# TensorE's signals outside the expert tiles come from a drain instruction instead of from the last matmul

## The chip, the core and the metric

The kernel runs on one core of one Trainium2 chip. The metric is the device time in microseconds (us) of one execution, without a profiler; lower is better. Besides that time there is one execution recorded by the hardware profiler, from which all rows below are taken. The core's engines are TensorE (PE in the rows, PEld for its weight loads, PEq or PEldq for its sequencer), VectorE (DVE), ScalarE (ACT), GpSimd (POOL) and SyncE (SP), which issues DMAs. They run their own instruction streams and meet only through semaphores.

## The reference

The input is `x` of 4 sequences x 1024 tokens x 128 channels, float32. Three residual steps follow one another:

```
x = x + 0.5 * moe(layernorm(x))      # 8 experts, 2 per token, hidden size 512
x = x + lru(layernorm(x))            # complex diagonal recurrence over the 1024 tokens
x = x + 0.5 * moe(layernorm(x))      # the same weights as the first

def moe(x):                          # router, top 2, softmax over the two
    val, idx = top_k(x @ router_w.T + router_b, 2)
    outs = [ (silu(h1) * h2) @ w2.T + b2  for each expert, h1, h2 = split(x @ w1.T + b1) ]
    return sum over the 2 chosen experts of softmax(val) * outs

def lru(x):                          # state s of 128 complex numbers for each sequence
    s[t] = Lambda * s[t-1] + (gamma * B) @ x[t]
    y[t] = Re(C @ s[t]) + D * x[t]
```

## The kernel before

Each sequence is one group g (0 to 3) of 1024 tokens, held as 8 blocks of 128 tokens. `f` is 0 for the first MoE and 1 for the second. The order on each engine is written out by hand, and every meeting of two engines is a semaphore.

There are four stretches. **Routing of the first MoE** (0 to 101 us of the profiled execution): for each group ScalarE normalises the tokens (L472, `xn`), TensorE transposes them in two halves of four blocks (`transpose_rows`, L1143), ScalarE copies each half out of the bank (L486, `xnt`), TensorE multiplies by the router's weights (`logits`, L1156), VectorE picks two experts per token (L737 to L748, `oh`), and TensorE counts the place of each token behind the earlier ones (`rank`, L1175 to L1180), from which VectorE makes slots (L768 to L778) that GpSimd uses to send the rows to memory (L417). At the end TensorE counts the tokens of each expert (L1168) and turns VectorE's list of tiles into a row (`tile_row_of`, L1185). VectorE and ScalarE split the weights into two float16 parts meanwhile (L517, L518, L825).

**Expert tiles of the first MoE** (101 to 301 us): 39 tiles of 256 rows, with `up` (L1274 to L1276), activation on ScalarE and VectorE (L551, L559, L1063, L1069) and `down` (L1288 to L1296). Their semaphores are untouched by the change.

**The recurrence and the second routing** (301 to 422 us): `lru_matrices` (L1211 to L1218) makes matrices, then the groups run through a loop on TensorE whose body is, for group g: `bu(g+1)` (L1231, input of the states), `cx(g+1, True)` (L1250, the part of the output that comes from the tokens), `transpose_rows` and `logits` of the second MoE for group g, `cx(g+1, False)` (L1254, the part that comes from the states, in two halves q = 0 and 1 with a signal each), `rank(1, g)`, and `transpose_rows` of the recurrence for group g+2. VectorE does the scan (`recurrence`, L962 to L979), adds the result (L986), and takes the statistics for the next normalisation (L687 to L711).

**Expert tiles of the second MoE** (422 to 633 us), with the routing of the last group put between tiles: `transpose_rows` behind tile 0, `logits` behind step 2, `rank` (with the count, L1168) behind step 5, `tile_row_of` behind step 10. The outputs are added and stored behind it (633 to 663 us).

TensorE's semaphores that the change touches, with who waits for them: `s_tr` (24 signals, from L1143; ScalarE's copies L486, and ScalarE's next normalisation), `s_logit` (8, L1156; VectorE's L737, GpSimd's pause, ScalarE's next copy), `s_rank` (8, L1180; VectorE's L768, GpSimd's pause), `s_cnt` (3, L1168; VectorE's L791), `s_listed` (3, L1185; VectorE's L814), `s_btr` (3, L1211 and L1218; ScalarE's L598 and L600), `s_bu` (4, L1231; VectorE's L962) and `s_cx` (8, L1254; VectorE's L986). That is 61 signals.

Of the kernel before, what the change touches and what calls it, by code (L numbers as in the profile page):

```python
# [13 lines left out]
P = 128  # L14
# [34 lines left out]
CHUNK = 4  # L49
# [5 lines left out]
def macaron_block(nc, x, nu_log, theta_log, b_re, b_im, c_re_t, c_im_t, d_vec, gamma_log,  # L55
                  router_t, router_b, w1_t, b1_t, w2_t, b2, out):
    ctx = ExitStack()
    with ctx:
# [1073 lines left out]
        def _(pe):  # L1132
            T = nc.tensor

            def transpose_rows(n):

                for c in range(2):
                    pe.wait_ge(s_xn, 2 * n + c + 1)
                    if n >= 1:

                        pe.wait_ge(s_xnt, 2 * (n - 1) + c + 1)
                    for j in range(4):
                        ins = T.transpose(t_ps[c][:, j * P:(j + 1) * P], xn[:, n % 2, 4 * c + j, :], ident[:, :])  # L1143
                    ins.then_inc(s_tr, 1)

            def logits(f, g):
                n, q = number["ffn", f, g], f * BATCH + g
                if q >= 1:

                    pe.wait_ge(s_oh, q)  # L1150
                for t in range(GT):
                    if t == 0:
                        pe.wait_ge(s_xnt, 2 * n + (2 if (f, g) == (1, LATE) else 1))
                    if t == GT // 2:
                        pe.wait_ge(s_xnt, 2 * n + 2)
                    ins = T.matmul(logit_bank(f, g)[:, t * NE:(t + 1) * NE], xnt[:, 2, t * P:(t + 1) * P], rwt[:, :],  # L1156
                                   start=True, stop=True)
                ins.then_inc(s_logit, 1)

            def rank(f, g):  # L1160
# [5 lines left out]
                if n is not None:  # L1166
                    pe.wait_ge(s_lg, q + 1)
                    T.matmul(count_bank(n)[:, 0:(g + 1) * NE], ones16[:, :],  # L1168
                             seen[:, f, 1:g + 2, :].rearrange("p g e -> p (g e)"),
                             start=True, stop=True).then_inc(s_cnt, 1)  # L1170
                if q >= 1:
# [4 lines left out]
                for t in range(GT - 1):  # L1176
# [3 lines left out]
                T.matmul(ranks, ones16[:, :], seen[:, f, g, :].unsqueeze(1).to_broadcast([P, GT, NE]),  # L1180
                         start=False, stop=True).then_inc(s_rank, 1)

            def tile_row_of(n):
                pe.wait_ge(s_entry, n + 1)
                T.matmul(list_row(n), entry[:, :], ident[:, 0:NTILE], start=True, stop=True).then_inc(s_listed, 1)  # L1185

# [17 lines left out]
            def lru_matrices():  # L1204
# [4 lines left out]
                for i in range(2):  # L1209
                    for k in range(CHUNK):  # L1210
                        ins = T.transpose(y_ps[i][:, k * P:(k + 1) * P], b_pow[:, i, k, :], ident[:, :])  # L1211
                    ins.then_inc(s_btr, 1)
                for k in range(CHUNK):
# [3 lines left out]
                    T.matmul(o, b_pow[:, 0, 0, :], c_pow[:, 0, k, :], start=(k > 0), stop=False)  # L1217
                    ins = T.matmul(o, b_pow[:, 1, 0, :], c_pow[:, 1, k, :], start=False, stop=True)  # L1218
                ins.then_inc(s_btr, 1)

            def bu(g):
# [7 lines left out]
                for i in range(2):  # L1229
                    for j in range(CHUNK):  # L1230
                        ins = T.matmul(up_ps[i][:, 0:NC], bt_pow[:, i, CHUNK - 1 - j, :], tokens[:, j, :, :],  # L1231
                                       start=(j == 0), stop=(j == CHUNK - 1))
                ins.then_inc(s_bu, 1)

            def cx(g, from_tokens):
# [8 lines left out]
                for q in range(CQ):  # L1244
                    for j in range(CHUNK):
# [6 lines left out]
                        else:  # L1252
                            for i in range(2):
                                ins = T.matmul(o, states[:, g % 2, i, q:q + CQ * (P - 1) + 1:CQ],  # L1254
                                               c_pow[:, i, j + 1, :], start=False,
                                               stop=(j == CHUNK - 1 and i == 1))
                    if not from_tokens:
                        ins.then_inc(s_cx, 1)

# [130 lines left out]
```

## Time and profile before

| | us |
|---|---|
| median of 3 runs without the profiler | 562.7 (562.64 to 563.27) |
| the profiled execution: span from its first to its last instruction | 662.6 |
| routing of the first MoE, in the profiled execution | 0 to 101 |
| expert tiles of the first MoE | 101 to 301 |
| recurrence and second routing | 301 to 422 |
| expert tiles of the second MoE | 422 to 633 |
| last outputs | 633 to 663 |

No other time of the profiled execution is given than its span. It is 99.9 us longer than the median without the profiler. A group of the profile names the line and the engine, what is written and read, how often, and the mean time of one. A wait tells which engine sat idle before which line, and whose signal ended it; `remote` stands where the semaphore moved at a time that fits no recorded end of an instruction, and `issue` where no signal fits. A matmul's start is recorded, its end is modelled. A float32 matmul stands as two records, a float32 transpose as one.

### The profile page before, as it was taken

The numbers are of one execution on the slowest core, as the hardware profiler recorded it, in microseconds if no ns is written. First come the engines' busy times: TensorE is split into PE (matmuls) and PEld (weight loads), VectorE is DVE, ScalarE is ACT, GpSimd is POOL, SyncE is SP. The second block draws the span as 40 slices with busy tenths as digits, with TensorE's granted clock in tenths as the row PEclk, the third lists the DMA queues.
The fourth block names the chain that finished last, engine by engine and source line by source line (L and its number), as shares of the span: only waits on it lengthen the run. The fifth ranks groups of instructions, "written<-read, shape, count | busy, mean of one in ns | idle before, by whom it ended". The sixth has DMA issues, their size and how long they took to land.

```text
span 662.6 us, 15921 instructions
## 1 busy us (share of the span) xinstructions
PE 481.3 (73%) x4657; PEld 412.2 (62%) x4657; DVE 425.0 (64%) x1368; ACT 350.1 (53%) x797; POOL 284.6 (43%) x307
## 2 busy tenths in 40 slices
PE   7740008777699999998688777387945999999920
PEld 4530007556589899885587766266823998989920
DVE  8840387445478898772998772556823777767725
ACT  5871225445367777772506533075613677777820
POOL 1477600655655444453000574715465444444540
PEclk9555558987989999999697896679776999999975
DMA  8241132433223232204300111213222333333128
GB/s 288 73 145 48 48 104 43 89 84 74 66 58 73 63 57 59 63 27 142 114 0 1 34 46 36 65 34 76 54 78 77 71 68 68 60 62 61 46 72 309
DMA packets 94563, 50.27 MB, mean 76 GB/s; under 512 B 81902, under 2 KB 84720, under 8 KB 94484
## 3 DMA queue, kind: packets, MB, share of 16 engines
q1 hardware_dynamic: 85396, 32.31, 20.6%
q0 software_dynamic: 9088, 16.94, 8.1%
q8 instruction: 45, 0.74, 0.5%
q14 instruction: 34, 0.28, 0.2%
HBM read 17.25 MB, written 23.24 MB: 61 GB/s over the span
## 4 chain that ended last, share of the span: by engine, by line
PE 47%; issue 30%; DVE 9%; DMA 4%; ACT 4%; SPq 2%; another core or an unknown queue 1%; POOL 1%; POOLq 0%; DVEq 0%; ACTq 0%
PE bank L1276 10%; PE bank L1274 10%; PE bank L1275 10%; PE bank L1296 5%; PE bank L1294 5%; PE bank L1295 5%; DMA yin<-y 3%; PE bank L1288 1%; DVE w1l L825 1%; DVE xres L948 1%; ACT wst L551 1%; DVE wst L1063 1%; DVE bn L996 1%; ACT xn L472 1%
## 5 line engine op out<-in xcount | busy, mean ns | idle before, releaser
L435 POOL DMA_INDIRECT y<-yout,meta x156 | 154.0, 987 | 212.5 <-ACT yout L569 153.2
L1063 DVE SCALAR_TENSOR_TENSOR wst<-bank,bias,wst 128x256 f32<-128x256 f32 x312 | 146.5, 479 | 118.3 <-ACT wst L551 99.9
L1274 PE MATMUL bank<-xt_t,w1h 128*128 128x256 f16 x624 | 177.6, 285 | 27.2 <-DVE w2l L825 15.6
L417 POOL DMA_INDIRECT rows<-rows,slot_i x128 | 128.6, 1004 | 142.2 <-DVE slot_i L778 81.6
L551 ACT ACTIVATE wst<-bank,bias 128x256 f32<-128x256 f32 x312 | 141.5, 477 | 87.2 <-remote 64.2
L1276 PE MATMUL bank<-xt_t,w1l 128*128 128x256 f16 x624 | 177.3, 284 | 6.9 <-issue 6.9
L1275 PE MATMUL bank<-xt_t,w1h 128*128 128x256 f16 x624 | 177.4, 284 | 5.0 <-issue 5.0
L1294 PE MATMUL bank<-w2h,wst 128*128 x624 | 125.9, 224 | 8.1 <-issue 6.8
L1296 PE MATMUL bank<-w2h,wst 128*128 x624 | 124.0, 223 | 8.9 <-issue 8.8
L1295 PE MATMUL bank<-w2l,wst 128*128 x624 | 123.8, 223 | 6.9 <-issue 6.9
L1069 DVE TENSOR_TENSOR wst<-wst 128x512 f16<-128x512 f32 x156 | 107.6, 690 | 11.5 <-ACT wst L559 7.2
L559 ACT CAST wst<-wst 128x512 f16<-128x512 f32 x156 | 96.5, 619 | 29.2 <-DVE wst L1063 19.8
L1274 PEld LDWEIGHTS bank<-xt_t,w1h 128*128 x624 | 63.6, 102 | 35.3 <-issue 28.8
L1276 PEld LDWEIGHTS bank<-xt_t,w1l 128*128 x624 | 63.6, 102 | 18.8 <-issue 9.3
L1294 PEld LDWEIGHTS bank<-w2h,wst 128*128 128x128 f16 x624 | 62.2, 100 | 18.8 <-issue 14.5
L472 ACT ACTIVATE xn<-xres,shift,rstd 128x128 f32<-128x128 f32 x96 | 38.2, 481 | 64.3 <-DVE shift L711 42.1
L1275 PEld LDWEIGHTS bank<-xt_t,w1h 128*128 x624 | 63.5, 102 | 13.1 <-issue 8.0
L1295 PEld LDWEIGHTS bank<-w2l,wst 128*128 128x128 f16 x624 | 62.3, 100 | 11.3 <-issue 8.7
L1296 PEld LDWEIGHTS bank<-w2h,wst 128*128 128x128 f16 x624 | 62.4, 100 | 9.8 <-issue 9.6
L569 ACT ACTIVATE yout<-bank,meta 128x128 f32<-128x128 f32 x156 | 48.4, 363 | 28.3 <-remote 24.2
L948 DVE TENSOR_TENSOR xres<-xres,yin 128x1024 f32<-128x1024 f32 x16 | 19.6, 1224 | 27.8 <-DMA yin<-y 27.3
L1143 PE MATMUL bank<-ident,xn 128*128 128x128 f32 x96 | 20.3, 353 | 18.7 <-ACT xn L472 10.6
(205 smaller groups left out, 522.4 us busy)
## 6 DMA issues: line engine op xcount, KB each, us to landing
yin<-y SPq DMA_DIRECT2D x16, 512.0 KB, 4.6
wst<-in_w_t SPq DMA_DIRECT2D x8, 512.0 KB, 5.8
y<-yout,meta POOLq DMA_INDIRECT x156
rows<-padrow SPq DMA_DIRECT2D x18, 130.0 KB
xres<-in_x SPq DMA_DIRECT2D x8, 256.0 KB, 5.4
wst<-in_w_t SPq DMA_DIRECT2D x8, 256.0 KB, 6.8
rows<-rows,slot_i POOLq DMA_INDIRECT x128
out<-xres SPq DMA_DIRECT2D x4, 512.0 KB, 6.7
```

The costliest lines, as they stand in the source:

```text
L417: pool.indirect_dma_start(out=rows_dram[f], out_offset=bass.IndirectOffsetOnAxis(ap=slot_i[:, k, f, g, t:t + 1], axis=0), in_=rows[:, k, g ...
L435: pool.indirect_dma_start(out=y_dram[f], out_offset=bass.IndirectOffsetOnAxis(ap=meta_i[:, t % METAS, r, 0:1], axis=0), in_=yout[:, t % OU ...
L551: nc.scalar.activation(gate[:, j, :], up_ps[j][:, 0:SLOT], ACT.Silu, scale=1.0 / WS, bias=bias[:, t % STEP, j:j + 1]).then_inc(s_gate[j], 1)
L559: nc.scalar.copy(acth[:, t % BUFS, 2 * half:2 * half + 2, :], act[:, 2 * half:2 * half + 2, :]).then_inc(s_acth[half], 1)
L1063: V.scalar_tensor_tensor(act[:, j, :], up_ps[j][:, SLOT:], bias[:, t % STEP, HB + j:HB + j + 1], gate[:, j, :], ALU.add, ALU.mult).then_in ...
L1069: V.tensor_tensor(actl[:, t % BUFS, h2, :], act[:, h2, :], acth[:, t % BUFS, h2, :], ALU.subtract).then_inc(s_actl[half], 1)
L1274: T.matmul(o, w1h[:, bass.ds(at, P)], xt_t[:, t % STEP, 0, :], start=True, stop=False)
L1275: T.matmul(o, w1h[:, bass.ds(at, P)], xt_t[:, t % STEP, 1, :], start=False, stop=False)
L1276: ins = T.matmul(o, w1l[:, bass.ds(at, P)], xt_t[:, t % STEP, 0, :], start=False, stop=True)
L1294: T.matmul(o, acth[:, t % BUFS, c, rs], w2h[:, bass.ds(at, P)], start=False, stop=False)
L1295: T.matmul(o, acth[:, t % BUFS, c, rs], w2l[:, bass.ds(at, P)], start=False, stop=False)
L1296: ins = T.matmul(o, actl[:, t % BUFS, c, rs], w2h[:, bass.ds(at, P)], start=False, stop=(c == HB - 1 and r == 1))
```

## The change

In `transpose_rows`, `logits`, `rank` (both signals), `tile_row_of`, `lru_matrices` (all three signals), `bu` and `cx`, the last matmul no longer increments the semaphore. Behind it stands a new instruction, a drain of TensorE, and that one increments the semaphore. A drain completes when TensorE has nothing left in work; instructions behind it on TensorE come after it. There are 61 of them. All matmuls stay, in the same order and number, and so do all waits; nothing changes in the program of another engine. `up` and `down` of the expert tiles keep the signal on the matmul.

```
 transpose_rows:
                     for j in range(4):
-                        ins = T.transpose(t_ps[c][:, j * P:(j + 1) * P], xn[:, n % 2, 4 * c + j, :], ident[:, :])
-                    ins.then_inc(s_tr, 1)
+                        T.transpose(t_ps[c][:, j * P:(j + 1) * P], xn[:, n % 2, 4 * c + j, :], ident[:, :])
+                    pe.drain().then_inc(s_tr, 1)
 logits:
-                    ins = T.matmul(logit_bank(f, g)[:, t * NE:(t + 1) * NE], xnt[:, 2, t * P:(t + 1) * P], rwt[:, :],
-                                   start=True, stop=True)
-                ins.then_inc(s_logit, 1)
+                    T.matmul(logit_bank(f, g)[:, t * NE:(t + 1) * NE], xnt[:, 2, t * P:(t + 1) * P], rwt[:, :],
+                             start=True, stop=True)
+                pe.drain().then_inc(s_logit, 1)
 rank:
-                             start=True, stop=True).then_inc(s_cnt, 1)
+                             start=True, stop=True)
+                    pe.drain().then_inc(s_cnt, 1)
...
-                         start=False, stop=True).then_inc(s_rank, 1)
+                         start=False, stop=True)
+                pe.drain().then_inc(s_rank, 1)
 tile_row_of:
-                T.matmul(list_row(n), entry[:, :], ident[:, 0:NTILE], start=True, stop=True).then_inc(s_listed, 1)
+                T.matmul(list_row(n), entry[:, :], ident[:, 0:NTILE], start=True, stop=True)
+                pe.drain().then_inc(s_listed, 1)
 lru_matrices (twice in the loop of L1211, once behind L1218):
-                    ins.then_inc(s_btr, 1)
+                    pe.drain().then_inc(s_btr, 1)
 bu:
-                ins.then_inc(s_bu, 1)
+                pe.drain().then_inc(s_bu, 1)
 cx:
                     if not from_tokens:
-                        ins.then_inc(s_cx, 1)
+                        pe.drain().then_inc(s_cx, 1)
```

## Rows read from the trace of the kernel before

**Rows 1.** Busy time of each engine by stretch, granted clock, DMA share and GB/s.
```profile
core 0: us, PE busy (x) PEld busy (x) DVE busy (x) ACT busy (x) POOL busy (x), PEclk, DMA share, GB/s
0.00:101.00 101.00, 31.57 (x161) 23.31 (x161) 58.51 (x286) 46.65 (x75) 45.07 (x65) 0.57 0.37 117
301.00:422.00 121.00, 89.69 (x556) 77.11 (x554) 85.95 (x373) 42.23 (x86) 36.38 (x37) 0.83 0.17 55
422.00:633.00 211.00, 182.72 (x1974) 157.82 (x1974) 130.94 (x310) 132.91 (x322) 101.03 (x103) 0.89 0.28 62
```

**Rows 2.** Waits of ScalarE and VectorE: who, for whom, us, times, longest.
```profile
ACT wst L551 <- remote: 64.2, 34, 9.9
ACT yout L569 <- remote: 24.2, 22, 4.8
ACT xnt L486 <- remote: 11.3, 4, 4.0
ACT k_lag L600 <- remote: 3.4, 1, 3.4
DVE lg L737 <- remote: 23.1, 2, 20.2
DVE slotf L768 <- remote: 6.1, 2, 4.8
DVE count_i L791 <- remote: 3.5, 1, 3.5
```

**Rows 3.** Timeline from 364 us: start, length, engine, line; idle before.
```profile
365.28 4.63 PE L1250 MATMUL bank<-k_lag,xnt 128*128 128x128 f32 x40
369.74 1.04 PE L1143 MATMUL bank<-ident,xn 128*128 128x128 f32 x8
373.64 1.07 ACT L486 COPY xnt<-bank 128x512 f32<-128x512 f32 x2 [3.95 <-remote]
```

**Rows 4.** Timeline around 360 us, weight loads among them.
```profile
358.92 0.88 PE L1254 MATMUL bank<-c_pow,states 128*128 128x128 f32 x6
...
359.63 0.19 PE L1175 MATMUL bank<-oh,before 128*128 128x64 f16 x1
...
359.83 0.69 DVE L986 TENSOR_TENSOR xres<-xres,bank 128x512 f32<-128x512 f32 x1 [1.29 <-PE bank L1254]
359.84 0.19 PE L1180 MATMUL bank<-seen,ones 128*128 128x64 f16 x1
...
359.87 1.07 PE L1143 MATMUL bank<-ident,xn 128*128 128x128 f32 x8
...
360.60 1.07 ACT L486 COPY xnt<-bank 128x512 f32<-128x512 f32 x2 [1.25 <-PE bank L1143]
361.72 0.30 PEld L1231 LDWEIGHTS bank<-xnt,bt_pow 128*128 128x128 f32 x2 [1.02 <-ACT xnt L486]
361.72 0.48 PE L1231 MATMUL bank<-xnt,bt_pow 128*128 128x256 f32 x1 [0.78 <-ACT xnt L486]
```

**Rows 5.** The records of L1231 from 361.6 to 365.5 us: minimum, median, maximum ns.
```profile
L1231 PE MATMUL bank<-xnt,bt_pow x16: 379/379/483, 361.7 to 365.1; 128*128 128x256 f32 x16
```

**Rows 6.** The drains that end each engine's program, from 633 us: ns, start.
```profile
L58 PEldq DRAIN  x1: 782/782/782, 633.9 to 633.9; - x1
L58 ACTq DRAIN  x1: 606/606/606, 634.8 to 634.8; - x1
```

**Rows 7.** TensorE's last matmul and ScalarE's last work, in the timeline.
```profile
634.16 0.22 PE L1296 MATMUL bank<-w2h,wst 128*128 x1
634.73 0.62 ACT L569 ACTIVATE yout<-bank,meta 128x128 f32<-128x128 f32 x2 [1.58 <-PE bank L1296]
```

**Rows 8.** The drain at TensorE's program start, where nothing was in work.
```profile
L1380 PEldq DRAIN  x1: 8/8/8, 0.3 to 0.3; - x1
```

**Rows 9.** Start of the first routing, in the timeline.
```profile
22.38 0.21 PE L1180 MATMUL bank<-seen,ones 128*128 128x64 f16 x1
22.41 3.56 PE L1156 MATMUL bank<-rwt,xnt 128*128 128x8 f32 x16
22.63 0.22 DVE L768 TENSOR_TENSOR slotf<-bank,rev_f 128x64 f32<-128x64 f32 x1
...
26.00 0.22 DVE L737 TENSOR_TENSOR lg<-bank,rbb 128x64 f32<-128x64 f32 x1 [0.95 <-PE bank L1156]
```

**Rows 10.** The recurrence's start, where TensorE waits, in the timeline.
```profile
329.46 4.63 PE L1250 MATMUL bank<-k_lag,xnt 128*128 128x128 f32 x40
335.67 4.04 PE L1254 MATMUL bank<-c_pow,states 128*128 128x128 f32 x32 [1.58 <-DVE states L979]
```

**Rows 11.** The half ahead of 350 us, where the second routing starts.
```profile
348.76 0.66 PE L1143 MATMUL bank<-ident,xn 128*128 128x128 f32 x4 [1.13 <-ACT xn L472]
```

More of the change, by code:

```diff
@@ L1210, in lru_matrices @@
                     for k in range(CHUNK):
-                        ins = T.transpose(y_ps[i][:, k * P:(k + 1) * P], b_pow[:, i, k, :], ident[:, :])
-                    ins.then_inc(s_btr, 1)
+                        T.transpose(y_ps[i][:, k * P:(k + 1) * P], b_pow[:, i, k, :], ident[:, :])
+                    pe.drain().then_inc(s_btr, 1)
                 for k in range(CHUNK):
@@ L1217, in lru_matrices @@
                     T.matmul(o, b_pow[:, 0, 0, :], c_pow[:, 0, k, :], start=(k > 0), stop=False)
-                    ins = T.matmul(o, b_pow[:, 1, 0, :], c_pow[:, 1, k, :], start=False, stop=True)
-                ins.then_inc(s_btr, 1)
+                    T.matmul(o, b_pow[:, 1, 0, :], c_pow[:, 1, k, :], start=False, stop=True)
+                pe.drain().then_inc(s_btr, 1)
             def bu(g):
@@ L1230, in bu @@
                     for j in range(CHUNK):
-                        ins = T.matmul(up_ps[i][:, 0:NC], bt_pow[:, i, CHUNK - 1 - j, :], tokens[:, j, :, :],
-                                       start=(j == 0), stop=(j == CHUNK - 1))
-                ins.then_inc(s_bu, 1)
+                        T.matmul(up_ps[i][:, 0:NC], bt_pow[:, i, CHUNK - 1 - j, :], tokens[:, j, :, :],
+                                 start=(j == 0), stop=(j == CHUNK - 1))
+                pe.drain().then_inc(s_bu, 1)
             def cx(g, from_tokens):
@@ L1253, in cx @@
                             for i in range(2):
-                                ins = T.matmul(o, states[:, g % 2, i, q:q + CQ * (P - 1) + 1:CQ],
-                                               c_pow[:, i, j + 1, :], start=False,
-                                               stop=(j == CHUNK - 1 and i == 1))
+                                T.matmul(o, states[:, g % 2, i, q:q + CQ * (P - 1) + 1:CQ],
+                                         c_pow[:, i, j + 1, :], start=False,
+                                         stop=(j == CHUNK - 1 and i == 1))
                     if not from_tokens:
-                        ins.then_inc(s_cx, 1)
+                        pe.drain().then_inc(s_cx, 1)
             def expert_of(f, t):
```

## Prediction

> **What bounds the kernel now.** I read the busy times by stretch first. TensorE's share is small in the first routing (31.57 of 101 us), where VectorE has the most work, but it is the busiest engine in the recurrence (89.69 of 121 us, VectorE 85.95) and in the second expert tiles (182.72 of 211 us) [rows 1]. The first expert tiles hold no edited instruction. Then I read the waits. ScalarE and VectorE wait 64.2 + 24.2 + 11.3 + 3.4 + 23.1 + 6.1 + 3.5 = 135.8 us in total for TensorE signals whose time fits no recorded end: the matmuls stand finished in the trace and their semaphore moves later [rows 2]. One case: the transposes end at 369.74 + 1.04 = 370.78 us, and ScalarE's copy starts at 373.64, after 3.95 us of idleness [rows 3]. The profiled span is 99.9 us longer than the median (662.6 against 562.7), and these waits are the only thing in the trace large enough to make that. So I take most of them for something that the run without the profiler doesn't have, and ask what the edited signals cost where no such lateness stands. The sum is therefore a difference, made on the undisturbed pieces of the profiled execution and added to the median.
>
> Last I read the timeline of the recurrence for who waits for whom. In one round of the loop TensorE goes through transposes, bu, cx from tokens, transposes, logits, cx from states, rank, and waits only for ScalarE's copies in between. From 359.63 to 359.87 us three lines follow each other without a gap: L1175 starts at 359.63 while L1254 ends at 358.92 + 0.88 = 359.80, and L1143 starts at 359.87 while L1180 ends at 359.84 + 0.19 = 360.03 [rows 4]. TensorE is the chain there; VectorE waits 1.29 us for L1254 and ScalarE 1.25 us for L1143 [rows 4].
>
> **What a drain removes.** It takes the increment off 61 matmuls. The increment costs TensorE nothing that shows: eight transposes with one increment in their middle take 1.04 us, and 40 records of L1250 with none take 4.63 us; less one record's pipeline of about 0.27 us that is 0.110 and 0.112 us a record [rows 3]. So no gain is booked.
>
> The Trainium skill has a rule by which that would be a gain (page "TensorE: Matmul & The Clock Gate", section "The cost: per-tile semaphore tail"): increments of concurrent small tiles serialise, at about 26 ns each. By it 61 increments fewer would be an estimate of 1.6 us less. The rows just named don't bear it out, and each drain still makes one increment.
>
> **What a drain adds, where TensorE has work behind it (price b).** (1) The overlap of one piece with the next is lost: 359.80 - 359.63 = 0.17 and 360.03 - 359.87 = 0.16 us [rows 4]. (2) The next piece's first weights can't be loaded ahead. The first record of bu, which came after a wait, took 483 ns, the others 379 ns [rows 4, 5]: 0.10 us. (3) The drain itself and the restart of the instruction stream. The trace has three drains. With nothing in work TensorE's takes 8 ns [rows 8]. ScalarE's last ends at about 634.8 + 0.606 = 635.4 us, its last work at 634.73 + 0.62 = 635.35: some 0.05 us [rows 6, 7]. TensorE's last ends at 633.9 + 0.782 = 634.7, its last matmul's modelled end is 634.16 + 0.22 = 634.38: about 0.3 us. But ScalarE, which waited 1.58 us for that matmul's own signal, went on at 634.73 too [rows 6, 7], so signal and drain came together there. I take 0.08 us for this part. Together b = 0.17 + 0.10 + 0.08 = 0.35 us. Its ends are 0.16 (the overlap alone) and 0.6 us (0.17 + 0.10 + 0.3 and a little).
>
> **What it adds for who waits (price d).** The signal comes d after the matmul's would have: 0.05 us by ScalarE's drain, between 0 and 0.3 by TensorE's own [rows 6, 7]. I take 0.05.
>
> The Trainium skill (page "PSUM — Partial Sum Buffer", section "Engine vs sequencer instructions") speaks against this change: put the increment on the producing matmul, and on a drain only where a barrier by itself is wanted, since a drain waits until the engine is fully idle. By that TensorE pays for each of them, as in the sum; were a drain no more than the 8 ns of the idle engine, the sum below would be near zero.
>
> **Where they lie.** First routing, 18 drains: TensorE mostly waits for others, which covers them. Exposed are the signal of rank, for which VectorE's L768 starts 0.04 us after L1180's end, and the logits behind it, for which VectorE waits 0.95 us [rows 9]: one b (rank's drain ahead of the logits) and with the count of the experts three d. Matrices, 3 drains: nothing, since TensorE then has idle products and waits for outputs from memory. Recurrence up to 348.76 us: TensorE waits 1.58 us for the states and 1.13 us for `xn` [rows 10, 11], each behind at most three drains (3 x 0.35 = 1.05 us): nothing, but that slack is then used up.
>
> From 348.76 us on each drain counts. To the transposes of the next round (369.74): transposes before logits, logits before cx, between the halves of cx, cx before rank, rank before transposes, bu before cx: 6 b. ScalarE's copies need the first half's signal (1 d), and the second half comes late by b, against 0.19 us of slack behind the first copy: about 0.13 us more. The next round is the same but for the logits, which wait for the first copy anyway: 5 b, 2 d and 0.33 us. The last piece, up to the list of tiles, has logits, the halves of cx, the count and the rank: 4 b, 2 d and 0.25 us. VectorE and ScalarE run beside this on their own chain (L986, statistics, normalisation), which only carries the first 3 b of a round, so it stays behind TensorE's. Second expert tiles: transposes, logits, count, rank and list each stand in a stream in which TensorE has work behind it: 5 b.
>
> **Sum.** 1 + 6 + 5 + 4 + 5 = 21 b = 7.35 us; 3 + 1 + 2 + 2 = 8 d = 0.40 us; 0.13 + 0.33 + 0.25 = 0.7 us. Together 8.4 us: 562.7 + 8.4 = 571.1 us. With the lower ends 21 x 0.16 + 0.3 = 3.7 us, so 566.4; with the upper ends 21 x 0.6 + 8 x 0.3 + 1.4 = 16.4 us, so 579.1.
>
> **Rivals.**
> Hidden. The drains cost, but ScalarE's copies and VectorE's chain set the pace of the recurrence once no signal is late, and the tiles' buffers absorb the rest. For it: VectorE is busy 85.95 us in that stretch against TensorE's 89.69 [rows 1]. Against it: the rows without a gap around 360 us [rows 4]. It would give 562.7 to 563.8 us, say 563.2. Chance 0.13.
> Late signals are real. This one ends faster. If part of the lateness also happens without the profiler, and a signal sent by the sequencer escapes it, the drains save it. At most 135.8 - 99.9 = 36 us of the waits can be real; the edited signals have 47.4 of the 135.8 us (all of them but L551 and L569) [rows 2], so 36 x 47.4 / 135.8 = 12.6 us, less the 8.4 us above: 4.2 us faster, 558.5 us. It decides from 0.4 us of saved lateness for each of the 21 exposed places. Against it: at the program's end the drain came no earlier than the matmul's own late signal [rows 6, 7]. Chance 0.08.
> The clock. The gaps come where TensorE's granted clock already switches between its two levels, 1.2 and 2.4 GHz (mean 0.83 of full in the recurrence) [rows 1]. If it spent a further tenth of the 89.69 us at the low level, that alone would be some 9 us: 580 us. The gaps are short beside the waits that are there already. Chance 0.05.
>
> **How the numbers follow.** Forecast 0.74 (slower, 566.4 to 579.1), clock 0.05 (slower), hidden 0.13 (same), late signals 0.08 (faster). Within 0.2% of the median, 1.1 us, is about what a measurement of this kernel can't tell from no change. So slower 0.79, same 0.13, faster 0.08. The predicted time is the likeliest case's, 571.1 us. For 8 times in 10 the range takes the forecast's whole span but its thinnest end and reaches down into the hidden case: 563.4 to 578.0 us.
>
> **What would show it.** In the profile after, TensorE should show 61 more drains; behind each in the recurrence the next weight load should start 0.2 us or more after the last matmul's end less its overlap, so that L1175 no longer starts before L1254's modelled end, but some 0.2 us behind it. The start of L986 behind L1254 should move by 0.1 us or less. The rounds of the loop should be some 2 us longer wherever no signal is late. I would be wrong if those gaps stand in the trace and the time doesn't move (hidden), if the drains' signals come early where the matmuls' came late (late signals), or if a drain holds TensorE for well over 0.6 us.

## The result and the profile after

| | median, us | all runs, us |
|---|---|---|
| before | 562.99 | 562.64 to 563.70 (4) |
| after | 569.12 | 563.88 to 571.47 (4) |

After / before is 1.0095, with a 95% interval of 1.0058 to 1.0131: 6.1 us slower than before, against the 8.4 us that were forecast (571.1 us, range 563.4 to 578.0). The profiled execution of the kernel after has a span of 566.5 us and took 568.23 us as a run.

The profiled execution of the kernel before (span 662.6 us) is no fair partner for that of the kernel after, since it holds 135.8 us of waits for late signals [rows 2]. The first experiment below, `e_none`, is the kernel before in all that it executes; its profile (span 560.6 us) has no such waits, and I compare with that. Its line numbers are 7 to 10 higher than those of the kernel after: transposes L1153 for L1143, logits L1166 for L1156, rank L1185 to L1190 for L1176 to L1181, `bu` L1241 for L1234, cx from tokens L1260 for L1253, cx from states L1264 for L1257, up products L1284 to L1286 for L1277 to L1279. The other experiment kernels are numbered like `e_none`, or one to three lines off.

Waits of the kernel after (engine, line, for whom: us, times, longest). Where [rows 2] had "remote", the untouched signals of the tiles (L551) now come from a matmul by name, and the changed ones from TensorE's sequencer (PEq), at the line of the drain:

```profile
ACT wst L551 <- PE bank L1279: 46.4, 64, 6.4
PE bank L1277 <- DMA xt_t<-rows: 21.3, 14, 5.3
ACT xnt L486 <- PEq L1144: 12.2, 13, 3.0
DVE xres L986 <- PEq L1261: 3.0, 2, 2.2
```

The stretches from the first expert tile to the matrices, from there to the first tile of the second stage, and from there to the last matmul, first of the kernel after, then of `e_none`. These answer to [rows 1], with bounds at the same instructions in both kernels:

```profile
core 0: us, PE busy (x) PEld busy (x) DVE busy (x) ACT busy (x) POOL busy (x), PEclk, DMA share, GB/s
66.58:247.92 181.34, 168.20 (x1950) 151.50 (x1951) 140.29 (x392) 131.22 (x313) 116.16 (x112) 0.96 0.34 75
247.92:359.31 111.39, 89.31 (x561) 73.08 (x561) 86.42 (x376) 43.31 (x86) 37.40 (x38) 0.88 0.18 60
359.31:538.36 179.05, 169.82 (x1986) 152.25 (x1986) 130.30 (x307) 138.05 (x322) 107.17 (x105) 0.98 0.35 73
```

```profile
66.81:248.96 182.15, 167.61 (x1951) 149.06 (x1951) 139.39 (x392) 130.11 (x313) 115.11 (x112) 0.97 0.34 74
248.96:351.46 102.50, 80.20 (x561) 68.93 (x561) 85.53 (x373) 42.59 (x86) 33.30 (x34) 0.91 0.19 62
351.46:531.38 179.92, 169.26 (x1986) 151.73 (x1986) 130.34 (x310) 138.85 (x322) 111.52 (x109) 0.98 0.35 74
```

The whole difference stands in the middle line: 111.39 against 102.50 us, 8.9 us more. All the rest is slightly shorter than in `e_none` (first routing 66.58 against 66.81 us, tiles 0.8 and 0.9 us shorter, tail 28.14 against 29.20 us), which leaves 5.9 us between the two spans. These are single executions; among the experiments below the middle stretch is 7.5 to 7.7 us longer than in `e_none` with the same 37 drains in it (`e_recurrence`, `e_all`), and 5.3 us in `e_drain_behind`.

What a drain does to TensorE stands in the timeline of the kernel after, at the end of one round of the loop. It answers to [rows 4]; columns: start, length, engine, line, idle before.

```profile
305.82 1.00 PE L1257 MATMUL bank<-c_pow,states 128*128 128x128 f32 x7
306.88 0.69 DVE L986 TENSOR_TENSOR xres<-xres,bank 128x512 f32<-128x512 f32 x1 [0.80 <-PEq L1261]
307.03 0.10 PEld L1176 LDWEIGHTS bank<-oh,before 128*128 128x128 f16 x1 [0.40 <-issue]
307.06 0.19 PE L1176 MATMUL bank<-oh,before 128*128 128x64 f16 x1 [0.23 <-issue]
...
307.26 0.19 PE L1181 MATMUL bank<-seen,ones 128*128 128x64 f16 x1
...
307.68 0.63 PE L1143 MATMUL bank<-ident,xn 128*128 128x128 f32 x4 [0.23 <-issue]
308.42 0.59 ACT L486 COPY xnt<-bank 128x512 f32<-128x512 f32 x1 [1.54 <-PEq L1144]
308.51 0.42 PEld L1143 LDWEIGHTS bank<-ident,xn 128*128 128x128 f32 x4 [0.44 <-issue]
308.54 0.63 PE L1143 MATMUL bank<-ident,xn 128*128 128x128 f32 x4 [0.23 <-issue]
```

The last product of cx ends at 305.82 + 1.00 = 306.82 us, by the model. VectorE's L986, which waited for it, starts 0.06 us later (before it was 359.83 - 359.80 = 0.03 us [rows 4]), so the drain passes the signal on some 0.03 us late. TensorE's own next weight load comes at 307.03, 0.21 us behind the end, and the same gap of 0.20 us stands behind rank (307.45 to 307.65) and between the halves of the transposes (308.31 to 308.51). Eight transposes, one row of 1.07 us before [rows 4], now take from 307.68 to 309.17, 1.49 us. That is one drain between them, and 0.42 us more.

### The profile page after: what moved, and what is told of

Read it like the earlier page. It is cut to its first block, busy times and chain, and to the rows that moved or that the text cites. A ratio compares the mean times of both kernels' runs of the same rounds, so it can differ in the third digit from the quotient of the medians.

```text
span 566.5 us, 15982 instructions
## 1 busy us (share of the span) xinstructions
PE 459.5 (81%) x4657; PEld 400.0 (71%) x4657; DVE 425.4 (75%) x1368; ACT 359.5 (63%) x797; POOL 301.3 (53%) x307
## 4 chain that ended last, share of the span: by engine, by line
PE 28%; SPq 17%; DVE 14%; issue 11%; POOL 9%; DMA 8%; PEld 7%; ACT 3%; PEldq 1%; POOLq 0%; ACTq 0%; DVEq 0%
POOL rows L417 8%; PE bank L1277 6%; PE bank L1279 6%; PE bank L1278 6%; SPq L344 6%; PE bank L1297 3%; PE bank L1298 3%; DMA yin<-y 3%; PE bank L1299 3%; PEld bank L1257 3%; SPq L354 2%; SPq L348 2%; DMA xt_t<-rows 2%; SPq L351 2%; DVE xres L948 2%
## 5 line engine op out<-in xcount | busy, mean ns | idle before, releaser
L435 POOL DMA_INDIRECT y<-yout,meta x156 | 162.1, 1039 | 118.2 <-ACT yout L569 83.5
L1063 DVE SCALAR_TENSOR_TENSOR wst<-bank,bias,wst 128x256 f32<-128x256 f32 x312 | 148.7, 480 | 78.3 <-ACT wst L551 76.2
L1277 PE MATMUL bank<-xt_t,w1h 128*128 128x256 f16 x624 | 174.3, 279 | 39.0 <-DMA xt_t<-rows 21.3
L417 POOL DMA_INDIRECT rows<-rows,slot_i x128 | 137.2, 1072 | 123.9 <-DVE slot_i L778 81.6
L551 ACT ACTIVATE wst<-bank,bias 128x256 f32<-128x256 f32 x312 | 145.7, 474 | 73.3 <-PE bank L1279 46.4
L1279 PE MATMUL bank<-xt_t,w1l 128*128 128x256 f16 x624 | 174.3, 279 | 0.0
L1278 PE MATMUL bank<-xt_t,w1h 128*128 128x256 f16 x624 | 174.2, 279 | 0.0
L1297 PE MATMUL bank<-w2h,wst 128*128 x624 | 122.5, 220 | 1.0 <-DVE wst L1069 0.4
L1298 PE MATMUL bank<-w2l,wst 128*128 x624 | 120.9, 220 | 0.0
L1299 PE MATMUL bank<-w2h,wst 128*128 x624 | 120.8, 220 | 0.0
L559 ACT CAST wst<-wst 128x512 f16<-128x512 f32 x156 | 95.5, 612 | 13.8 <-DVE wst L1063 11.3
L1277 PEld LDWEIGHTS bank<-xt_t,w1h 128*128 x624 | 62.4, 100 | 48.2 <-issue 42.9
L1279 PEld LDWEIGHTS bank<-xt_t,w1l 128*128 x624 | 62.5, 100 | 8.7
L1297 PEld LDWEIGHTS bank<-w2h,wst 128*128 128x128 f16 x624 | 61.4, 98 | 7.1 <-issue 4.3
L1278 PEld LDWEIGHTS bank<-xt_t,w1h 128*128 x624 | 62.5, 100 | 4.8
L1299 PEld LDWEIGHTS bank<-w2h,wst 128*128 128x128 f16 x624 | 61.4, 98 | 0.0
L1143 PE MATMUL bank<-ident,xn 128*128 128x128 f32 x96 | 18.9, 330 | 11.8 <-ACT xn L472 9.1
```

The costliest lines, as they stand in the source:

```text
L417: pool.indirect_dma_start(out=rows_dram[f], out_offset=bass.IndirectOffsetOnAxis(ap=slot_i[:, k, f, g, t:t + 1], axis=0), in_=rows[:, k, g ...
L435: pool.indirect_dma_start(out=y_dram[f], out_offset=bass.IndirectOffsetOnAxis(ap=meta_i[:, t % METAS, r, 0:1], axis=0), in_=yout[:, t % OU ...
L551: nc.scalar.activation(gate[:, j, :], up_ps[j][:, 0:SLOT], ACT.Silu, scale=1.0 / WS, bias=bias[:, t % STEP, j:j + 1]).then_inc(s_gate[j], 1)
L559: nc.scalar.copy(acth[:, t % BUFS, 2 * half:2 * half + 2, :], act[:, 2 * half:2 * half + 2, :]).then_inc(s_acth[half], 1)
L1063: V.scalar_tensor_tensor(act[:, j, :], up_ps[j][:, SLOT:], bias[:, t % STEP, HB + j:HB + j + 1], gate[:, j, :], ALU.add, ALU.mult).then_in ...
L1277: T.matmul(o, w1h[:, bass.ds(at, P)], xt_t[:, t % STEP, 0, :], start=True, stop=False)
```

## The experiments

In the experiments every place that the change touches calls one helper, `signal(ins, semaphore)`, and a variable `stage` says which part of the program is being issued.

### No drain anywhere, and each stage alone

```diff
+def signal(ins, semaphore):
+    if stage[0] in DRAINED:
+        pe.drain().then_inc(semaphore, 1)
+    else:
+        ins.then_inc(semaphore, 1)
```

`e_none` has `DRAINED = ()`, `e_routing` has `("routing",)` (18 drains), `e_recurrence` `("recurrence",)` (37), `e_tiles` `("tiles",)` (6).

> The kernel before with no drain at all, written through the same helper as the next three (every signal on its matmul). All theories expect 562.7 to 563.7 us without the profiler. For its profile there are two theories. (A) The late TensorE signals of the first profile of the kernel before (135.8 us of waits put down to remote, span 662.6 us) come and go from execution to execution of one and the same kernel: then this profile can show a span near 561 us with signals within 0.02 us of the matmul's modelled end. (B) Signals on matmuls are late whenever the profiler records and drains cure it: then the span is again near 660 us.

> Drains in the first routing only (18 of 61). The theory of the restart price (each drain costs TensorE 0.24 us where the next weight load follows at once and 0.39 us where a wait of two semaphores follows, as the profile after shows, and only where others wait for TensorE) expects +0.3 to +1.0 us over the kernel before. The rival that the first routing carries the loss, since its spans are bound by VectorE that waits for TensorE in each group, expects +3 us or more here.

> Drains from the matrices to the list of tiles only (37 of 61). The restart price expects some +4.5 us (three rounds of about 1.5 us), since TensorE is the chain there. The rival that VectorE's and ScalarE's chain sets the pace, or that the delay is taken up behind it where the first tiles wait for GpSimd's rows, expects +0 to +1.5 us.

> Drains between the second MoE's tiles only (6 of 61). The restart price expects +1 to +2 us if TensorE is the bound there. The rival that the first ten steps of the second tiles wait for rows from memory anyway (TensorE waited 21.3 us for xt_t in the profile after) expects 0 to +0.4 us. A second rival is that these six disturb more than their own time, because the clock falls or the order of the row sends shifts: +3 us or more.

| kernel | median, us | ratio to before | 95% interval |
|---|---|---|---|
| e_none | 562.88 | 1.0012 | 0.9984 to 1.0041 |
| e_routing | 563.91 | 1.0019 | 0.9991 to 1.0046 |
| e_recurrence | 570.17 | 1.0136 | 1.0101 to 1.0172 |
| e_tiles | 564.58 | 1.0050 | 1.0024 to 1.0076 |

The recurrence carries the cost: its 37 drains alone cost as much as all 61, or more, and 7.7 us where some 4.5 were expected. The 18 drains of the first routing can't be told from nothing, and the 6 in the tiles cost 0.5%, which is 2.8 us (1.4 to 4.3) where 1 to 2 were expected. `e_none` also settles the late signals. In its profile the engines wait for TensorE's matmuls by name and no wait is "remote", and the same holds for the other eleven profiles of this study. The lateness in [rows 2] belonged to that one execution.

The price in the tiles is plain at the rank product of the second stage, in `e_none` and in the kernel after:

```profile
381.99 0.19 PE L1190 MATMUL bank<-seen,ones 128*128 128x64 f16 x1
382.02 0.28 PE L1284 MATMUL bank<-xt_t,w1h 128*128 128x256 f16 x1
```

```profile
391.25 0.19 PE L1181 MATMUL bank<-seen,ones 128*128 128x64 f16 x1
...
391.77 0.28 PE L1277 MATMUL bank<-xt_t,w1h 128*128 128x256 f16 x1 [0.33 <-issue]
```

Start to start it was 0.03 us and is 0.52 us: 0.49 us for one drain. The other five cost less or about as much. By the same reading in `e_tiles`, `e_all` and the kernel after it is 0.5 us behind the logits, 0.2 behind the count of the experts, 0.15 to 0.4 behind the list, and some 0.5 to 0.7 behind the two halves of the transposes together. That makes about 2 us, inside the interval of the measured 0.50% (1.4 to 4.3 us).

### All drains, and what of them costs: the late signal or the restart

`e_all` has all three stages in `DRAINED` and is the change itself. In `e_drain_behind` the matmul keeps its increment and the drain follows it without one, so nobody waits for the drain but TensorE. `e_two_drains` has two drains in a row at each place.

```diff
 e_drain_behind:
-    pe.drain().then_inc(semaphore, 1)
+    ins.then_inc(semaphore, 1)
+    pe.drain()
 e_two_drains:
+    pe.drain()
     pe.drain().then_inc(semaphore, 1)
```

> All 61 drains, as in the changed kernel, on this chip beside the next three. If the three stretches simply add (7.7, 2.8 and 1.1 us were measured for recurrence, tiles and routing), it takes 11 to 12 us more than the kernel before; if a delay in the recurrence takes the place of one in the tiles behind it (the first ten tiles wait for rows from memory anyway), 6 to 9 us.

> All 61 drains are there, but the signal stays on the last matmul and the drain behind it signals nothing. The theory that TensorE's restart is the whole price (signal only 0.02 us later) expects the time of the kernel with all drains within 1 us. The rival that the lateness of the signal costs the rest of the program expects it clearly faster than that, by 3 us or more.

> Two drains behind one another in each of the 61 places. The prediction's part (3) says that most of a drain's price is the restart of a stream that ran empty, not the drain instruction: the second finds nothing in work (8 ns at the program's start) and should cost 0.06 us or less each, so +0.5 to +1.5 us over all drains. Rival: each drain costs its fetch and wait anew, 0.1 us or more in each of 25 exposed places and more for the waiting engines: +3 us or more over all drains.

| kernel | median, us | ratio to before | 95% interval |
|---|---|---|---|
| e_all | 569.96 | 1.0101 | 1.0046 to 1.0156 |
| e_drain_behind | 568.23 | 1.0109 | 1.0074 to 1.0143 |
| e_two_drains | 569.67 | 1.0087 | 1.0059 to 1.0115 |

All drains together cost 5.7 us by the ratio of `e_all`, and not the 11 to 12 us of the three stages added up. With the signal back on the matmul the kernel is as slow as with it on the drain. The two intervals alone would still allow a difference of some 3 us either way. The rows are finer: the first round of the loop takes 21.64 us in `e_drain_behind` and 21.66 and 21.67 in `e_recurrence` and `e_all` (rows below), each with one spell of lower clock. So who waits for the signal loses nothing that can be seen; the price is that TensorE stops and starts again. The second drain in a row adds nothing to the median, where 0.5 to 1.5 us were expected. In the trace it adds 0.07 us each time: here are the two groups of four transposes in the matrices, with no other instruction between them, in `e_none`, with one drain (kernel after, weight loads), and with two.

```profile
248.96 1.07 PE L1221 MATMUL bank<-ident,b_pow 128*128 128x128 f32 x8 [0.89 <-ACT yout L570]
```

```profile
247.89 0.42 PEld L1214 LDWEIGHTS bank<-ident,b_pow 128*128 128x128 f32 x4 [1.04 <-issue]
248.63 0.42 PEld L1214 LDWEIGHTS bank<-ident,b_pow 128*128 128x128 f32 x4 [0.31 <-issue]
```

```profile
248.49 0.63 PE L1222 MATMUL bank<-ident,b_pow 128*128 128x128 f32 x4 [0.89 <-ACT yout L570]
249.28 0.65 PE L1222 MATMUL bank<-ident,b_pow 128*128 128x128 f32 x4 [0.15 <-issue]
```

From the start of the first group to that of the second it is 249.28 - 248.49 = 0.79 us with two drains and 248.63 - 247.89 = 0.74 us with one. Undrained it is about half of 1.07 less one record's length: (1.07 - 0.27) / 7 = 0.114 us a step, 0.46 us for four. By the single records of the trace the step across the drain grows from 0.11 to 0.353 us with one and to 0.427 us with two. So one drain costs 0.24 us here, the next 0.07 us.

### Half of the recurrence's drains

`e_rec_tr` has only the drains behind the transposes of `xn` in the recurrence, `e_rec_not_tr` only the others. By the records of the two traces these are 14 and 23 of the 37, and not 16 and 21 as the expectations have it: seven groups are transposed in that stretch, two halves each.

```diff
-    if stage[0] in DRAINED:
+    if stage[0] == "recurrence" and semaphore is s_tr:        # e_rec_tr
+    if stage[0] == "recurrence" and semaphore is not s_tr:    # e_rec_not_tr
```

> In the recurrence stretch, drains only behind the transposes (16 of 37). The restart theory says that most of these are covered, because TensorE waits for ScalarE's copies behind them in the clean profile without drains: +0.3 to +1.5 us. My prediction booked some 2 us for them. The rival that transposes with their idle gaps are what lets the clock fall expects +3 us or more.

> In the recurrence stretch, drains behind all but the transposes (21 of 37). Restart theory: 5 exposed restarts a round, 0.12 + 0.24 + 0.39 + 0.39 + 0.24 = 1.4 us, for three rounds some 4 to 4.5 us, and more where TensorE's clock falls in the states' part of cx (each spell at half clock lengthened a cx by 1.2 us in the two drained profiles): +4 to +7.5 us. The rival (transposes carry the loss): +0 to +3 us.

| kernel | median, us | ratio to before | 95% interval |
|---|---|---|---|
| e_rec_tr | 566.92 | 1.0066 | 1.0037 to 1.0096 |
| e_rec_not_tr | 569.67 | 1.0121 | 1.0082 to 1.0160 |

The other 23 cost 6.8 us, as expected. The transposes' 14 cost 3.7 us. At most 1.5 was expected, because ScalarE's copies, which TensorE then waits for anyway, were to cover them; the rival, by which the clock falls there, had said 3 us or more. Together the halves make 1.9% and the whole stage 1.36%, but by their intervals (0.5% and 0.4% to either side) that is no difference. The miss of `e_rec_tr` says that a count of exposed restarts isn't all. What the count leaves out shows in the three pieces from the first transposes of the loop to the list of tiles (columns as above, PEclk the third number from the end). First `e_none`, then `e_recurrence`, two rounds of `e_drain_behind`, and one round of `e_tiles`, whose recurrence has no drain:

```profile
297.80:317.17 19.37, 16.49 (x131) 15.24 (x130) 18.17 (x78) 12.66 (x27) 3.84 (x4) 1.00 0.04 12
317.17:335.45 18.28, 16.18 (x131) 15.13 (x130) 16.83 (x76) 11.25 (x23) 13.34 (x14) 1.00 0.17 53
335.45:347.16 11.71, 7.30 (x69) 6.81 (x67) 9.94 (x48) 5.50 (x7) 8.96 (x10) 1.00 0.15 47
```

```profile
297.17:318.83 21.66, 18.92 (x130) 16.65 (x130) 19.58 (x83) 12.93 (x27) 4.83 (x5) 0.92 0.05 14
318.83:339.83 21.00, 18.82 (x131) 16.58 (x130) 16.87 (x77) 11.55 (x23) 14.33 (x14) 0.92 0.14 46
339.83:353.56 13.73, 9.51 (x69) 8.45 (x68) 8.88 (x45) 5.61 (x7) 10.68 (x11) 0.88 0.17 54
```

```profile
295.68:317.32 21.64, 18.89 (x130) 16.72 (x130) 19.63 (x83) 12.93 (x27) 4.80 (x5) 0.92 0.04 13
317.32:336.79 19.47, 17.39 (x131) 15.25 (x130) 16.43 (x76) 11.56 (x23) 13.38 (x13) 1.00 0.14 46
```

```profile
296.60:316.05 19.45, 17.81 (x132) 16.73 (x131) 18.23 (x78) 12.72 (x27) 3.84 (x4) 0.91 0.04 12
```

The second round takes 18.28 us without drains, 19.47 with them at full clock, and 21.00 with them and a mean clock of 0.92. That mean is one spell of 3.4 us at the lower level (1.2 GHz), with full clock around it. Here are the two spells in `e_recurrence`:

```profile
302.40:305.80 3.40, 3.32 (x16) 3.03 (x15) 2.96 (x15) 1.85 (x7) 0.00 (x0) 0.51 0.00 0
322.90:326.30 3.40, 3.32 (x17) 3.03 (x16) 2.99 (x15) 2.06 (x6) 2.79 (x3) 0.50 0.12 39
```

They fall on cx from the states, 32 products without a wait for another engine in them, which then takes longer. Ahead of the first fall TensorE had stopped and restarted three times in about four microseconds, behind each half of the transposes and behind the logits; the clock is back at full while it works on. Here is cx from the states in `e_none`, in `e_tiles` (a spell, no drain) and in `e_recurrence` (a spell and one drain in it):

```profile
301.73 4.09 PE L1264 MATMUL bank<-c_pow,states 128*128 128x128 f32 x32
```

```profile
300.52 5.58 PE L1264 MATMUL bank<-c_pow,states 128*128 128x128 f32 x32
```

```profile
301.60 5.83 PE L1264 MATMUL bank<-c_pow,states 128*128 128x128 f32 x32
```

A spell costs this piece 5.58 - 4.09 = 1.5 us. Yet the round of `e_tiles` that holds it is only 0.08 us longer (19.45 against 19.37). The first round of an undrained kernel has waits of TensorE that take the spell in:

```profile
306.29 0.20 PE L1185 MATMUL bank<-oh,before 128*128 128x64 f16 x1 [0.47 <-DVE oh L746]
306.33 0.32 PE L1188 MATMUL bank<-oh,ones 128*128 128x56 f16 x7
306.51 0.19 PE L1190 MATMUL bank<-seen,ones 128*128 128x64 f16 x1
306.54 1.07 PE L1153 MATMUL bank<-ident,xn 128*128 128x128 f32 x8
309.15 2.64 PE L1241 MATMUL bank<-xnt,bt_pow 128*128 128x256 f32 x11 [1.55 <-ACT xnt L487]
```

In `e_none` rank waits 0.47 us for VectorE and `bu` 1.55 us for ScalarE's copy of the transposes. ScalarE starts that copy only at 308.03 us, behind its copy of the rows (from 306.24, 1.88 us), although the transposes are done at 307.61. By the round of `e_tiles` the slack is about one microsecond and a half. It took in a spell where there was no drain; with the drains as well the round is 2.3 us longer.

The kernel after has a spell of 6.8 us in its second round (321.4 to 328.3 us), and this round takes 1.35 us more than that of `e_recurrence`:

```profile
318.22:340.57 22.35, 20.26 (x132) 18.01 (x130) 16.92 (x77) 11.56 (x23) 15.10 (x15) 0.85 0.14 46
```

That is why its middle stretch grew by 8.9 us and not by 7.5. `e_rec_tr` has a spell of 6.8 us in its first round and one of 3.4 us in its second, and these rounds are 2.2 and 1.0 us longer than those of `e_none`; the piece up to the list has none and is 0.4 us longer.

The spells, counted in the profiles of all kernels without extra products (one profile each; a fall while TensorE waits for the list isn't counted):

| recurrence | profiles | spell in round 1 | in round 2 | in the piece up to the list | transposes of round 1 to list of tiles, us |
|---|---|---|---|---|---|
| no drain (e_none, e_routing, e_tiles) | 3 | 2 | 0 | 2 | 49.4, 50.0, 50.0 |
| 14 drains (e_rec_tr) | 1 | 1 | 1 | 0 | 52.9 |
| 23 drains (e_rec_not_tr) | 1 | 1 | 0 | 1 | 54.8 |
| all (e_drain_behind, e_recurrence, e_all, after, e_two_drains) | 5 | 5 | 4 | 4 | 54.8, 56.4, 56.4, 57.8, 57.8 |

### The clock, tried with idle products

If spells at the lower clock are part of the price, products that keep TensorE at work in the waits should lower it. Both kernels of this pair get the same extra products (on data that nobody reads) in each round of the loop; one has no drain, the other all 61.

```diff
+    pe.wait_ge(s_oh, BATCH + g)
+    idle_products(2)
     logits(1, g)
...
     transpose_rows(lru, g + 2)
+    idle_products(3)
```

> No drain, but in each round of the recurrence 2 idle products (128x512, 0.22 us each at the upper clock) ahead of the logits and 3 behind the transposes of the next group, where TensorE waits for ScalarE's copies in the clean profiles (0.4 and 1.6 us). It computes the same. If the spells of half clock in this loop (none to two in the undrained profiles) cost time there, it takes 0 to 1.5 us less than the kernel before; the rival that the products only stand in the way expects +0.5 to +2 us.

> All 61 drains and the same idle products. Theory: about half of the drains' cost in the recurrence is TensorE's clock, which falls to half in each round of the drained profiles (a round took 19.5 us without a fall and 21.0 us with one; without drains 18.3). If the products keep the clock up, this kernel is within 3.5 us of the one with the products and no drains, and its profile shows at most one spell of half clock between the first round and the list of tiles. Rival: the restarts alone carry the loss, and the distance between the two stays 5.5 to 7 us as without the products.

| kernel | median, us | ratio to before | 95% interval |
|---|---|---|---|
| e_fill_none | 565.13 | 1.0020 | 0.9987 to 1.0053 |
| e_fill_all | 566.62 | 1.0041 | 1.0009 to 1.0072 |

Without drains the products gain nothing (0 to 1.5 us less was expected, and 1.1 us more measured, with no change inside the interval). With them in both kernels the 61 drains cost 0.2% (interval 0.5% to either side) in place of 0.9 or 1.0%; the medians are 1.5 us apart, where at most 3.5 were expected and 5.5 to 7 by the rival. The kernel with drains and more work for TensorE is also some 3 us faster than `e_two_drains` on the same chip, which has twice the drains. The two rounds of `e_fill_all`:

```profile
297.60:318.07 20.47, 18.50 (x136) 15.75 (x135) 19.23 (x82) 12.93 (x27) 4.71 (x5) 1.00 0.05 14
318.07:337.85 19.78, 18.36 (x136) 15.65 (x135) 16.91 (x76) 11.56 (x23) 13.11 (x14) 1.00 0.14 45
```

Both rounds run at full clock and are 1.2 us shorter than those of `e_recurrence`, although each holds five more products; the piece up to the list has a spell, the one that was expected at most. From the first transposes to the list it takes 54.2 us, against 49.45 in `e_fill_none`. So 4.75 us of the drains stay in that stretch, and the distance of the medians (1.5 us) is smaller than the trace of the stretch says. Part of it may be given back later (last section of the next part). The intervals of the medians (each about 0.3% wide to either side) allow no finer statement; the rows of the rounds, with and without a spell, are the stronger evidence.

## Why the prediction was right, and where its sum was not

**What bounds the kernel.** Right. The late signals of [rows 2] were taken as absent without the profiler, and in none of the other twelve profiles are they there. The gap where TensorE restarts came where the prediction put it: L1176 starts 307.06 - 306.82 = 0.24 us behind the modelled end of cx (forecast 0.2), and L986 moved by 0.03 us (forecast at most 0.1).

**Price b, 0.35 us.** Right in kind and near in size, though not one number. By the records of the traces, start to start, less the step without a drain, it is 0.24 us where the next product follows directly, 0.39 to 0.42 where the instruction stream waits for a semaphore in between, and 0.48 to 0.59 ahead of the tiles' products, where a register operation is in between too. The drain ends 0.02 us behind the last product, and from its end to the next weight load it is 0.05, 0.18 and 0.30 us in these three cases. So the part that the sum had at 0.08 us is 0.07 to 0.32.

**Price d, 0.05 us.** Too high, and without effect. Each of the drains of the kernel after ends 0.02 us behind the last matmul's modelled end, and `e_drain_behind`, where d is zero, is as slow as `e_all`. The 0.3 us between the modelled end and the end of the program's last drain [rows 6, 7] was the lateness of that execution: it is 0.05 us in each of the other twelve profiles. The 782 ns in [rows 6] aren't a price either. In the kernel after the drains' rows are as long as the matmuls in front of them need (minimum, median, maximum ns):

```profile
L1144 PEldq DRAIN  x24: 628/674/2163, 11.1 to 364.9; - x24
L1261 PEldq DRAIN  x8: 2100/2823/3663, 283.4 to 347.4; - x8
```

**First routing and matrices, 0.5 and 0.** Not contradicted: `e_routing` is at 1.0019 with no change inside its interval, and the first tile starts at 66.5 to 67.1 us in all twelve profiles, with these drains or without. The start of the recurrence costs nothing either. From the matrices' first transposes to those of the first round it is 247.92 to 296.47 = 48.55 us after, and 248.96 to 297.80 = 48.84 in `e_none`, with 11 drains in between.

**Tiles, 1.75.** Borne out: 2.8 us with an interval of 1.4 to 4.3, and about 2 us by the rows.

**Recurrence, 6.2.** The stretch from the loop's first transposes to the list grew by 7.0 us in `e_recurrence` and `e_all` and by 8.5 in the kernel after. Without a spell the restarts cost about half of the forecast, and the spells bring the rest and more. That the sum comes near is the luck of two errors that go against each other:

| piece | forecast | restarts, full clock | with a spell |
|---|---|---|---|
| round 1 | 6 b + d + 0.13 = 2.3 | 1.0 (20.47 - 19.46) | 2.3 (21.66 - 19.37) |
| round 2 | 5 b + 2 d + 0.33 = 2.2 | 1.2 (19.47 - 18.28) | 2.7 (21.00 - 18.28) |
| to the list | 4 b + 2 d + 0.25 = 1.75 | 1.4 (13.72 - 12.30), 1.1 at most by `e_two_drains` | 2.0 (13.72 - 11.71) |

The 1.0 of round 1 is the pair with extra products (its undrained round takes 19.46 us). In the last line no profile with the drains of the change has this piece free of a spell, so its first number is taken between pieces that both hold one (12.30 in `e_routing`, 12.31 in `e_tiles`), and its second against the piece of `e_none` that holds none. `e_two_drains` has twice the drains there and no spell:

```profile
342.11:354.95 12.84, 8.07 (x69) 7.00 (x68) 8.91 (x45) 5.60 (x7) 9.55 (x10) 1.00 0.15 47
```

It takes 12.84 - 11.71 = 1.1 us more than `e_none`, so single drains cost no more than that in this piece, and the spell 13.72 - 12.84 = 0.9 us or more.

The step that failed is "each drain counts from 348.76 us on". In a round of the undrained kernel TensorE also waits for others, which the disturbed profile hid: 0.39 us for `xnt`, 0.17 for `oh` and 1.54 for `xnt` again in round 2 of `e_none`.

```profile
317.17 1.04 PE L1153 MATMUL bank<-ident,xn 128*128 128x128 f32 x8
318.59 1.92 PE L1166 MATMUL bank<-rwt,xnt 128*128 128x8 f32 x16 [0.39 <-ACT xnt L487]
320.37 4.02 PE L1264 MATMUL bank<-c_pow,states 128*128 128x128 f32 x32
324.56 0.20 PE L1185 MATMUL bank<-oh,before 128*128 128x64 f16 x1 [0.17 <-DVE oh L746]
...
327.43 3.72 PE L1241 MATMUL bank<-xnt,bt_pow 128*128 128x256 f32 x16 [1.54 <-ACT xnt L487]
```

After the change the first two are gone and the last is 0.70 us, so about 0.39 + 0.17 + 0.84 = 1.4 us is covered. TensorE restarts eight times in such a round with work at hand, at 0.24 to 0.42 us each, which makes some 2.7 us; 1.2 us of it remains (19.47 - 18.28, in the round of `e_drain_behind` at full clock, where the last wait is 0.68 us). This is the "hidden" rival, true for about half of the restarts and not for the rest.

What filled the gap is the rival "clock". It was given 0.05 and a size of 9 us. The size was wrong, but spells at 1.2 GHz are there: in thirteen of fifteen pieces with all drains, against four of nine without any (table above), at 1.3 to 1.5 us each where no slack is left to take them in. Over the recurrence this makes some 3.4 to 3.7 of 7.0 us (the difference of the two right columns, 1.3 + 1.5, and 0.6 to 0.9 for the last piece), though the last part stands in two of the three undrained kernels too. That a spell costs this time in a drained kernel is shown by the rounds with and without one. That the drains bring the spells is likely but not shown: the counts come from one profile of each kernel, and in the first round two of the three undrained ones have a spell too. The second round speaks most clearly for it, with none of three against four of five. `e_fill_all`, where the two rounds have none, shows that a drained kernel can run them at full clock, in one profile. Why the clock falls at just this place isn't shown.

The Trainium skill (page "PSUM — Partial Sum Buffer", section "Engine vs sequencer instructions") wants the increment on the producing matmul, and says of a drain that it waits until the engine is fully idle. The trace agrees with the second: each drain of the kernel after ends 0.02 us behind the last product's modelled end. In time its rule is borne out by `e_none` against `e_all` (1.0012 and 1.0101); `e_drain_behind` (1.0109) adds that the drain costs this even where the increment stays on the matmul. The gain that the prediction worked out from the Trainium skill, page "TensorE: Matmul & The Clock Gate", section "The cost: per-tile semaphore tail" (1.6 us, an estimate for concurrent small tiles), was not seen: the kernel after is 6.1 us slower.

**Late signals are real, 0.08.** Fallen: `e_none`, whose profile has no late signal, takes 562.9 us and the kernel before 562.7, and no kernel with drains is faster.

**What is left.** The stages cost 0.19 + 1.36 + 0.50 = 2.05% apart and 1.0% together. The three intervals together make 2.05 ± 0.52%, and `e_all` is at 1.01 ± 0.55%, so these just about meet, and the gap may be smaller than it looks. It isn't settled. The traces offer a part of it. When the recurrence ends later, TensorE waits less for transposed rows (`xt_t`) in the second tiles: 9.4 us in the kernel after, 10.4 in `e_recurrence`, 11.4 in `e_all` and 10.7 in `e_fill_all`, against 13.3 in `e_none`, 12.4 in `e_tiles`, 14.9 in `e_routing` and 14.6 in `e_fill_none`. The stage from its first product to the last takes 178.7 to 179.5 us in the first four and 179.9 to 184.2 in the others. So a recurrence with drains gets something back there, and the drains of the tiles add only 179.48 - 178.69 = 0.8 us from `e_recurrence` to `e_all`, where they cost about 2 us by the rows. The other four profiles fit in part: 9.5 to 11.3 us of such waits in `e_drain_behind`, `e_rec_not_tr` and `e_two_drains`, 13.1 in `e_rec_tr`, and stages of 179.6 to 181.0 us. No kernel was made to test this; it stays a reading of twelve profiles. The first tiles, which no edit touches, vary from 180.4 to 184.6 us among the same runs, for a cause that stays open. So the total of 6.1 us lies near the forecast of 8.4 in part by luck: the recurrence cost a little more than its 6.2 us, by other ways than forecast, and something behind it gave part back. No variant here is faster than the kernel before.

## What to carry to other kernels

Put the increment on the matmul whose result is wanted: a drain cost its producer 0.24 to 0.5 us each time it had work behind it, and the consumer gained nothing. Before adding up such prices, take a profile without odd waits and look for TensorE's own waits in each round, since these covered up to a microsecond and a half of a round here. Look also at the PEclk column of each round: a spell at half clock in a dense piece cost more here than any single drain, and no count of instructions shows it.

## What the runs showed of the hardware

- One profiled execution of a kernel had 135.8 us of waits for TensorE signals that came after the recorded ends, and a span of 662.6 us; a kernel that executes the same instructions had none and 560.6 us. A profile so far from the median is to be taken again before its waits are read.
- A second drain right behind the first costs 0.07 us, against 0.24 us for the first, and 61 second drains nothing that the medians could tell (1.0087, 12 runs, against 1.0101, 6 runs).
- What stands between drain and next weight load matters more than the drain: 0.05 us with nothing in between, 0.18 with a wait, 0.30 with a wait and a register operation.
- Work that nobody needs went with a faster kernel where there were drains: 1.0041 for all of them with extra products, 1.0101 without (and 1.0087 for twice as many), and the clock at 1.00 in two rounds where `e_recurrence` had 0.92. Without drains it went with none (1.0020).
